# Eight 128-row projections rewritten as staggered pairs of 64-row products

## What was changed

The eight units ("P", 0, 0, j) leave the list's loop on TensorE and are issued ahead of it by a loop of their own. Each product of 128 contraction rows becomes two of 64, a lower one (array rows 0 to 63) and an upper one (64 to 127), both into the unit's bank: the lower 12 first, the upper 12 after them. The upper products of a unit are issued 15 places behind its lower ones, alternately with the lower products of the unit after it, so that neighbours in the queue use different row halves and different banks. A new semaphore holds a unit's upper products until its lower ones are done. The other engines' programs stay as they were.

```diff
@@ -929,6 +929,7 @@
         ps_s, ps_pt, ps_ln = ps("ps_s"), ps("ps_pt"), ps("ps_ln")
         ps_pv = [ps(f"ps_pv{i}") for i in range(2)]
 
+        s_lower = sem("s_lower")
         s_unit, s_act_took, s_dve_took = sem("s_unit"), sem("s_act_took"), sem("s_dve_took")
         s_raw = [sem(f"s_raw{i}") for i in range(RAW)]
         s_w_hi, s_w_lo = sem("s_w_hi"), sem("s_w_lo")
@@ -1348,8 +1349,37 @@
                                                 stop=(k == KC - 1 and i == 2))
                 last.then_inc(s_unit, 1)
 
+            def half_product(j, n, half):
+
+                w, hd = j // 2 % 2, 2 * (j // 4) + j % 2
+                k, i = n // 3, n % 3
+                rows, (ha, hw) = slice(half * T, (half + 1) * T), ((0, 0), (0, 1), (1, 0))[i]
+                return nc.tensor.matmul(bank(("P", 0, 0, j))[:], (wq, wk)[w][ha][rows, k, hd * P:(hd + 1) * P],
+                                        xT[hw][rows, k, 0:HALF], start=(n == 0 and half == 0),
+                                        stop=(n == 11 and half == 1))
+
+
+
+            for j in range(10):
+                if j < 8:
+                    wait_bank(pe, ("P", 0, 0, j))
+                for n in range(12):
+                    if j < 8:
+                        lower = half_product(j, n, 0)
+                        if n == 11:
+                            lower.then_inc(s_lower, 1)
+                    before = 12 * (j - 1) + n - 3
+                    if 0 <= before < 96:
+                        if before % 12 == 0:
+                            pe.wait_ge(s_lower, before // 12 + 1)
+                        last = half_product(before // 12, before % 12, 1)
+                        if before % 12 == 11:
+                            last.then_inc(s_unit, 1)
+
             for st in steps:
                 what, g = st[0], st[1]
+                if what == "P" and g == 0 and st[2] == 0:
+                    continue
                 if what in UNITS:
                     wait_bank(pe, st)
                 if what == "P":
```

## What the kernel has to compute

```python
x = x + gru(cond, x)                       # x: 64 sequences x 64 steps x 512
shift1, scale1, gate1, shift2, scale2, gate2 = split(cond @ ada_w + ada_b, 6)
x1 = ln(x) * (1 + scale1) + shift1
q, k, v = split(x1 @ qkv_w + qkv_b)        # 16 heads of 128 each
x2 = x + gate1 * (attention(q, k, v) @ out_w + out_b)
h = gelu((ln(x2) * (1 + scale2) + shift2) @ ffn_w1 + ffn_b1)
out = x + x2 + gate2 * (h @ ffn_w2 + ffn_b2)
```

## The kernel as it stood

| what | value |
|---|---|
| time, median of 3 runs | 3020.37 us (3020.03 to 3021.91) |
| profiled execution | 3021.72 us, its span 3019.9 us |
| granted TensorE clock over the span | 0.997 of full speed |
| TensorE products busy | 2980.0 us, 99% of the span |
| TensorE weight loads busy | 2370.1 us, 78% |
| VectorE / ScalarE / GpSimd busy | 1356.4 / 1044.7 / 497.0 us |
| chain that ended last: unit products at L1347 | 39% of the span |

### One profiled run, no edit

The page is one execution under the profiler, slowest core; times in us unless marked ns, Lnnn a source line. Parts: engine busy times, 40 slices in busy tenths (PEclk is TensorE's granted clock), DMA queues, the critical chain, the costliest instruction groups (busy, mean ns, idle before and its releaser), DMA issues.

```text
span 3019.9 us, 49529 instructions
## 1 busy us (share of the span) xinstructions
PE 2980.0 (99%) x20625; PEld 2370.1 (78%) x20625; DVE 1356.4 (45%) x2125; ACT 1044.7 (35%) x1808; POOL 497.0 (16%) x683
## 2 busy tenths in 40 slices
PE   8999999998999999999999999999999999999999
PEld 5766767667888888878888887888888878888887
DVE  3444444443343563543446536334464363344632
ACT  4344344343222343332223433322343342233432
POOL 2232333320000220220002204000121040002202
PEclk9999999999999999999999999999999999999999
DMA  5311111122111232321212224112133141122321
GB/s 159 99 43 42 45 44 40 44 65 86 38 60 61 85 109 78 111 75 52 64 64 81 98 80 141 43 46 74 60 102 105 49 136 46 50 76 76 112 70 63
DMA packets 158722, 224.38 MB, mean 74 GB/s; under 512 B 15148, under 2 KB 89924, under 8 KB 158500
## 3 DMA queue, kind: packets, MB, share of 16 engines
q1 hardware_dynamic: 158500, 221.22, 23.5%
HBM read 195.67 MB, written 25.43 MB: 73 GB/s over the span
## 4 chain that ended last, share of the span: by engine, by line
PE 44%; issue 27%; POOL 4%; DMA 1%; DVE 1%; SPq 0%; ACT 0%; POOLq 0%; DVEq 0%; ACTq 0%
PE ps_u L1347 39%; PE ps_s L1409 2%; PE ps_pv L1435 2%; POOL y L1149 1%; PE ps_pt L1418 1%; POOL y L1123 1%; DMA gt<-gate_dram 1%; POOL y L1152 0%; POOL y L1126 0%; POOL xr L1143 0%; DMA res_dram<-xr 0%; POOL rstd L1137 0%; PE ps_ln L1444 0%; DVE shared_lo L1243 0%; POOL veps L1133 0%
## 5 line engine op out<-in xcount | busy, mean ns | idle before, releaser
L1347 PE MATMUL ps_u<-xnT_hi,shared_hi 128*128 128x512 f32 x2048 | 698.5, 398 | 4.0 <-PEq L73 4.0
L1347 PE MATMUL ps_u<-xnT_lo,shared_hi 128*128 128x512 f32 x1280 | 500.2, 391 | 0.0
L1347 PEld LDWEIGHTS ps_u<-xnT_hi,shared_hi 128*128 128x128 f32 x2048 | 385.8, 188 | 86.6 <-issue 4.4
L1347 PE MATMUL ps_u<-shared_lo,xnT_hi 128*128 128x512 f32 x1024 | 319.4, 393 | 1.4 <-DVE shared_lo L1243 1.4
L1347 PE MATMUL ps_u<-xnT_hi,shared_lo 128*128 128x512 f32 x768 | 284.6, 391 | 0.0
L1347 PEld LDWEIGHTS ps_u<-xnT_lo,shared_hi 128*128 128x128 f32 x1280 | 241.3, 189 | 47.2
L1123 POOL TENSOR_TENSOR y<-y,gt 128x512 f32<-128x512 f32 x32 | 45.0, 1407 | 1371.6 <-DVE y L1297 1370.7
L1214 ACT CAST at_hi<-ps_pv 128x512 fp32r<-128x512 f32 x128 | 68.7, 589 | 546.7 <-PE ps_pv L1435 546.7
L1297 DVE TENSOR_TENSOR y<-ps_u,y 128x512 f32<-128x512 f32 x192 | 131.9, 688 | 229.9 <-PE ps_u L1347 229.9
L1347 PE MATMUL ps_u<-wo_hi,at_hi 128*128 128x512 f32 x576 | 224.8, 390 | 1.8 <-issue 1.8
L1347 PE MATMUL ps_u<-wo_lo,at_hi 128*128 128x512 f32 x576 | 224.2, 389 | 0.0
(11 more groups left out here) (179 smaller groups left out, 5326.2 us busy)
## 6 DMA issues: line engine op xcount, KB each, us to landing
raw<-in_L_cond_qkv_w_dram SPq DMA_DIRECT2D x120, 512.0 KB, 3.8
raw<-in_L_cond_ffn_w_dram SPq DMA_DIRECT2D x64, 512.0 KB, 3.6
raw<-in_L_cond_out_w_dram SPq DMA_DIRECT2D x40, 512.0 KB, 3.4
xr<-res_dram SPq DMA_DIRECT2D x56, 256.0 KB, 2.8
x_pair<-in_x_dram SPq DMA_DIRECT2D x64, 128.0 KB, 2.7
x_res<-in_x_dram SPq DMA_DIRECT2D x128, 64.0 KB, 2.2
res_dram<-xh SPq DMA_DIRECT2D x128, 64.0 KB, 2.1
gt<-gate_dram SPq DMA_DIRECT2D x64, 128.0 KB, 3.1
```

What stands on the lines that cost most here:

```text
L1347: last = nc.tensor.matmul(bank(st)[:], a(ha, k), w(hw, k), start=(k == 0 and i == 0), stop=(k == KC - 1 and i == 2))
```

## On the chip

About level: a run takes 0.20% more time than it did.

The changed kernel takes 3026.64 us (3025.39 to 3027.97, 13 runs) where the kernel before takes 3020.38 us (3019.44 to 3022.03, 13 runs): 6.26 us more, a ratio of 1.0020 with the interval 1.0012 to 1.0028. The profiled executions are 3027.32 us (span 3025.5) and 3021.72 us (span 3019.9).

What follows compares the result with a forecast made beforehand. TensorE was taken to bound the changed stretch: 111 slots instead of 96, 13 slow as before, the other 98 taking 22.3 us where 83 took 18.86, so 3.4 us more: 3023.8 us, range 3021.3 to 3031.0.

Steps and rivals of the forecast that it cites:

- two likelier outcomes: Whole-kernel time: within 0.2% of before, chance 0.66, and slower by over 0.2%, chance 0.30.
- two overlapped halves cost one whole product: First group's projections on TensorE: two row halves working at once take one full product's time, no less.
- the strongest way to the other side: First projections: halves of 512 columns do not overlap, 192 slots in a row, 21.8 us more, 3042.2 us; no separate chance.
- The stagger, 15 more slots for 3.4 us: First projections: upper half runs 15 products behind the lower, so 111 slots where there were 96, 3.4 us more.
- 13 slots in the slow-clock stretch as before: Start of the first projections: 13 slots at the slow clock, unchanged; the other 98 take 22.3 us.
- milder way to a slower time: First projections: half an array's work lets the clock rise later, about 6 us more in all, 3026.3 us; no separate chance.
- The likeliest case: First projections: halves overlap, slow stretch stays at 13 slots, stagger adds 3.4 us, 3023.8 us.
- the new waits cost nothing: First projections: bank waits and the wait on the lower half come three or more slots later, priced at nothing.

## Looking back

### Why the prediction was right, and which term was too small

The forecast was 3.4 us more, 3023.8 us, with a range of 3021.3 to 3031.0. The measured 3026.64 us lies in that range, at 6.26 us or 0.2% more (0.12 to 0.28%), on the border between its two likelier outcomes. The mechanism that was forecast, a stagger that costs its slots, makes up a good half of it.

**The main cause.** The change saves no array time and leaves half of the array idle for some 15 products at either end of the stretch, and the idle half at the start also delays the rise of TensorE's clock. In the profiled executions the two together lengthen the stretch by 4.83 us, of 5.6 us by which the span grew; the median time went from 3020.38 to 3026.64 us. With the same 64-row halves in an order in which no half is ever alone, the kernel took 3020.81 us against 3020.88 before, and the cost was gone (2.4 us less to 3.0 us more, by the interval).

**That two overlapped halves cost one whole product: right.** It was inferred from the pv products (17 ns each in alternating row halves, against 34 ns for the 128-row score products). In the changed kernel two halves start in the same moment (716.29 and 716.29), and pairs come every 0.227 us, which is what a whole product took before. The Trainium skill says in "TensorE: Matmul & The Clock Gate", Part 3: Packing small matmuls, that products addressed to different tiles of the array run concurrently; the trace agrees with its 0.227 us. So the strongest way to the other side, halves one after the other at 3042.2 us, did not occur.

**The stagger, 15 more slots for 3.4 us: right.** With the lone lower products moved to where the clock is already full (two units left whole ahead of them), the kernel took 3.93 us more than before; with the idle upper half filled with extra products, 3.66 us more. In the profiles of both the clock rose early, so 3.7 to 3.9 us is the price of the stagger without the late clock, to within the 3 us either way that the intervals leave. The stretches are sharper. Those two took 26.82 and 27.16 us with a rise 3.2 and 3.8 us after the first product. A product takes 0.427 us at the slow level and 0.227 at the full one, so a microsecond more at the slow level costs 0.47 us; with a rise at 5.1 us, as in the kernel before, they would take 27.7 and 27.8 us (an estimate from these numbers), where 24.29 + 3.4 = 27.7 was forecast.

**"13 slots in the slow-clock stretch as before": this step failed.** The clock rose 8.5 us after the first product instead of 5.1 us; for the first 5.5 us only one half of the array worked. In the stretch that is (8.5 - 5.1) x 0.47 = 1.6 us by the clock alone, an estimate from single profiles; in the measured times it is 6.26 - 3.93 = 2.3 to 6.26 - 3.66 = 2.6 us. The intervals of the three times overlap, so the times alone do not separate them; the granted clock does. It rose 3.2 to 5.1 us after the first product in the four kernels in which both halves of the array worked from the start (the kernel before, the two just named, and the order in which no half is ever alone), 8.5 us after it with a stagger of 15 products, and 14.1 us after it with a stagger of 27 (3031.43 us). The prediction had named this as its milder way to a slower time, with twice the slow stretch and 3026.3 us. The measured 3026.64 us is nearly that, but partly by luck: the slow stretch became 1.7 times as long and not twice, and the stretch grew by 4.83 us where that way adds 5.9. The likeliest case should have been built on it: the change halves the array's work exactly where the clock was low and waiting to rise.

**That the new waits cost nothing: right.** In the order without lone halves all 192 halves and their waits on the other half remain, at 3020.81 us. The bank waits are others there, since each unit has its own bank; in the changed kernel itself TensorE's products are busy for 1.00 of every microsecond from 692 to 720 us.

**What stays open.** The stretch itself is accounted for: the 14 slots that the upper half runs alone after the last lower product take 3.2 us and the late clock 1.6 us, 4.8 us of the measured 4.83. The span grew by 5.6 us and the median time by 6.26 us. 0.19 us lie ahead of the stretch, 0.15 us between its end and the first pv products. The rest comes much later, in steps that the change does not touch: the ScalarE drain that the kernel before begins at 1948.68 us stands 4.48 us later in the changed kernel, the one at 2439.99 us 5.60 us later. What moves them there is open, and so are the 0.7 us between profile and median. The first projection itself stands anywhere between 689.89 and 691.74 us in the six profiles, before any changed product has run, and a rise of the clock that varies by a microsecond or two from one execution to the next, as it does among the profiles here, would add to that; that these make the difference was only argued. That two halves cannot write one bank at once, as the Trainium skill has it ("TensorEngine Tiling (Array Packing)", Gotcha 1: PSUM Pressure), was not tried: every pair here writes two banks.

### What to carry to other kernels

Splitting full 128-row products into overlapping 64-row halves came out even at best here, 3020.81 against 3020.88 us, since two halves together took the slot of one whole product. What row halves can be worth shows in products that have only 64 rows to begin with: the pv products here come every 17 ns in alternating halves, the score products of 128 rows every 34 ns. A stagger costs its length in slots, with one half of the array idle at the start and the other at the end; where its head fell on an engine that had just stood still, the clock also stayed low for longer. So begin a stretch after a pause with whole products, and put partial ones where the granted clock is already full: with the first two units left whole the cost was 3.93 us instead of 6.26.

### What the runs showed of the hardware

- The granted clock did not rise while one half of the array worked alone, although products were in flight all the time (1.00 us of every microsecond from 692 us on): it stayed at 0.50 through 10.4 us of lone products with the stagger at 27 places, and rose 3.7 us after the other half joined; with the stagger at 15 places it rose 3.0 us after.
- The other direction does not mirror it: at the end of the changed kernel's stretch one half ran alone from 717.2 to 720.4 us, and with the stagger at 27 places from 720.2 to 725.9 us, and the products still came every 0.227 us with the granted clock at 1.00.
- Extra work can save time: 15 added half products beside the lone ones brought the cost over the kernel before from 6.26 down to 3.66 us, and the stretch from 29.12 to 27.16 us.
- Going from 64-row halves back to whole products cost about 0.2 us: from the last half at 720.14 to the third whole product at 721.03 it took 0.89 us, where three starts at 0.227 us take 0.68.
